# Scratch in PSUM, answers and output in chunks, pairs of edge tiles, and 125-row scatters beside layer zero's experts

## What was changed

- In `bin_slots` for the dst list the one-hot, the product, the accumulated `hi` and the accumulated tile blocks lie in PSUM; the last step of each accumulation writes SBUF. The number of operations is the same.
- The 22 rounds beside layer zero's experts scatter 125 rows (`rows=B`) in place of 128. The other rounds stay at 128.
- `finite_residual` is gone. `take_answers` for one expert a token does its work in five chunks of 1280 columns (`finite_answers`), and POOL issues the last five rounds of scatters behind its 25 gathers, in the same block.
- In layer 3 SP stores the output in five chunks, each as soon as its additions are done; the store's own block is gone.
- `edge_scores` makes the one-hots with four operations, one per tile, and combines tiles in pairs, in a PSUM area of two banks; the mark that pushes padding edges' scores down (field 6) is added to all scores at the end in one operation. The transposed records (`pr`) share a bank with the one-hots.
- `edge_sums` copies the row of numbers to PSUM once, and its one-hots read it there.

```diff
-def scatter_records(pool, m, key, c0, c1, sent):
-
-    pay = records(m, key)
+def scatter_records(pool, m, key, c0, c1, sent, rows=P):
+
+    pay = records(m, key)[:rows]
     for c in range(c0, c1):
         pool.indirect_dma_start(
-            out=m.ldram[key], out_offset=bass.IndirectOffsetOnAxis(ap=m.slots[:, c:c + 1], axis=0),
+            out=m.ldram[key], out_offset=bass.IndirectOffsetOnAxis(ap=m.slots[:rows, c:c + 1], axis=0),
             in_=pay[:, c * PF:(c + 1) * PF], in_offset=None).then_inc(sent, 16)
     pool.wait_ge(sent, 16 * (c1 - c0))
 
 
-def meanwhile(m, rounds):
+def meanwhile(m, rounds, rows=P):
 
     def also(block):
         r0 = m.placed
         m.placed = r0 + rounds
         sent = m.sem("sent")
-        block.gpsimd(lambda pool: scatter_records(pool, m, "dst", r0 * EU, m.placed * EU, sent))
+        block.gpsimd(lambda pool: scatter_records(pool, m, "dst", r0 * EU, m.placed * EU, sent, rows))
...
+        his = blks = None
+        if key == "dst":
+            W["onehot"], W["tmp"], his = (m.psum(n)[:rows, 0:cols] for n in ("onehot", "tmp", "his"))
+            blks = m.psum("blks")[:, 0:NT]
...
-                link(v.tensor_scalar(W["hi"], W["key"], float(B), None, ALU.is_ge))
-                for b in range(2, NBLK if key == "dst" else NBLK + 1):
-                    link(v.scalar_tensor_tensor(W["hi"], W["key"], float(B * b), W["hi"], ALU.is_ge, ALU.add))
+                last = NBLK - 1 if key == "dst" else NBLK
+                his = W["hi"] if his is None else his
+                link(v.tensor_scalar(his, W["key"], float(B), None, ALU.is_ge))
+                for b in range(2, last + 1):
+                    link(v.scalar_tensor_tensor(W["hi"] if b == last else his, W["key"], float(B * b), his, ALU.is_ge,
+                                                ALU.add))
...
-def vector_onehots(v, m, lst, i, g, onehot, hot_ready):
-
-    v.tensor_tensor(onehot[:, ring(g), :], m.cst[:, C_IOTA:C_IOTA + B].unsqueeze(1).broadcast_to([P, EG, B]),
+def tile_onehots(v, m, lst, i, g, onehot, hot_ready):
+
+    for q in range(EG):
+        o = v.tensor_scalar(onehot[:, g * EG + q, :], m.cst[:, C_IOTA:C_IOTA + B],
+                            lst[:, ds(i * RT + (g * EG + q), 1), 1], None, ALU.is_equal)
+    o.then_inc(hot_ready, 1)
+
+
+def vector_onehots(v, numbers, lst, i, g, onehot, hot_ready):
+
+    v.tensor_tensor(onehot[:, ring(g), :], numbers.unsqueeze(1).broadcast_to([P, EG, B]),
...
-    unit_experts(nc, m, l, meanwhile(m, 22) if l == 0 else move_records(m, NT - m.moved) if l == 1 else None)
+    unit_experts(nc, m, l, meanwhile(m, 22, B) if l == 0 else move_records(m, NT - m.moved) if l == 1 else None)
     take_answers(nc, m, l, K)
-    if l == 0:
-        finite_residual(nc, m, m.bufb[:B, 0:XW], meanwhile(m, 5))
...
-        first_added = m.sem("first_added")
+        first_added, second_added, stored, sent = (
+            m.sem(n) for n in ("first_added", "second_added", "stored", "sent"))
...
+                if K == 1:
+                    first, m.placed = m.placed, m.placed + 5
+                    scatter_records(pool, m, "dst", first * EU, m.placed * EU, sent)
+
+            if K == 1:
+                block.vector(finite_answers(m, arrived))
+                return
...
-                            if K == 1:
-                                v.tensor_scalar(got(t, k), got(t, k), w, None, ALU.mult)
-                            else:
-                                add = v.scalar_tensor_tensor(x, got(t, k), w, x, ALU.mult, ALU.add)
-                        if K == 2 and k == 0:
+                            add = v.scalar_tensor_tensor(x, got(t, k), w, x, ALU.mult, ALU.add)
+                        if k == 0:
                             add.then_inc(first_added, 1)
                             v.wait_ge(first_added, g + 1)
+                        else:
+                            add.then_inc(second_added, 1)
+
+            if l == 3:
+                @block.sync
+                def _(sp):
+                    out = m.out.rearrange("(t p) w -> p t w", p=B)
+                    x = m.X[:, :].rearrange("p (t w) -> p t w", w=D)
+                    for g in range(CH):
+                        sp.wait_ge(second_added, g + 1)
+                        sp.dma_start(out[:, g * TU:(g + 1) * TU, :], x[:, g * TU:(g + 1) * TU, :]).then_inc(stored, 16)
+                    sp.wait_ge(stored, 16 * CH)
+
+
+def finite_answers(m, arrived):
+
+
+    big = 3.4028234663852886e38
+    n = TU * D
+    kept, mask = m.bufa[:B, 0:n], m.bufa[:B, n:2 * n].bitcast(I32)
+    limits = m.bufa[:B, 2 * n:2 * n + 2]
+    steps = m.sem("steps")
+
+    def program(v):
+        link = Chain(v, steps).link
+        v.memset(limits[:, 0:1], 1e4)
+        link(v.memset(limits[:, 1:2], -1e4))
+        for g in range(CH):
+            y = m.bufb[:B, g * n:(g + 1) * n]
+            x = m.X[:, g * n:(g + 1) * n]
+            w = m.weight[0][:, g * TU:(g + 1) * TU].unsqueeze(2).broadcast_to([B, TU, D])
+            v.wait_ge(arrived[g], 16 * TU)
+            link(v.memset(kept, 0.0))
+            y3 = y.rearrange("p (t w) -> p t w", w=D)
+            link(v.tensor_tensor(y3, y3, w, ALU.mult))
+            link(v.tensor_tensor(mask, y, y, ALU.is_equal))
+            link(v.copy_predicated(kept, mask, y))
+            for k, test in ((0, ALU.is_gt), (1, ALU.is_lt)):
+                link(v.tensor_scalar(mask, kept, big if k == 0 else -big, None, test))
+                link(v.copy_predicated(kept, mask, limits[:, k:k + 1].broadcast_to([B, n])))
+            link(v.tensor_tensor(x, x, kept, ALU.add))
+
+    return program
...
-        pr, pw, pe_ = ([psum(f"{n}{i}") for i in range(2)] for n in ("pr", "pw", "pe"))
+        pe_ = [psum(f"pe{i}") for i in range(2)]
+        pw = [nc.alloc_psum_tensor(m.name(f"pw{i}"), [P, 2, 512], F32) for i in range(2)]
         pt = [nc.alloc_psum_tensor(m.name(f"pt{i}"), [P, 1024], BF16) for i in range(2)]
+        pr = [pt[i][:, EG * P:].bitcast(F32) for i in range(2)]
...
-                    vector_onehots(v, m, lst, i, g, onehot, hot_ready)
+                    tile_onehots(v, m, lst, i, g, onehot, hot_ready)
 
                 def combine(i, g):
                     s3 = sums[:, ring(g), :]
                     q0 = (g % 2) * EG
                     v.wait_ge(gathered[g], i * (16 * EG) + 16 * EG)
-                    for j in range(g * EG, (g + 1) * EG):
+                    for j in range(g * EG, (g + 1) * EG, 2):
                         q = j % (2 * EG)
-                        tgt = pw[j % 2]
-                        v.wait_ge(spread_done, i * RT + (j + 1))
-                        if j % 2 == 0:
-                            v.wait_ge(enc_done, i * (RT // 2) + (j // 2 + 3))
-                        v.tensor_tensor(enc[:, q, :], enc[:, q, :], tgt[:, 0:D], ALU.mult)
-
-                        v.scalar_tensor_tensor(sums[:, j, :], rows[:, j, D:W], lst[:, ds(i * RT + j, 1), 6],
-                                               tgt[:, D:W], ALU.add, ALU.add).then_inc(combined, 1)
-                    v.wait_ge(combined, i * RT + (g * EG + EG + 2))
+                        tgt = pw[j // 2 % 2]
+                        v.wait_ge(spread_done, i * (RT // 2) + (j // 2 + 1))
+                        v.wait_ge(enc_done, i * (RT // 2) + (j // 2 + 3))
+                        v.tensor_tensor(enc[:, q:q + 2, :], enc[:, q:q + 2, :], tgt[:, :, 0:D], ALU.mult)
+                        v.tensor_tensor(sums[:, j:j + 2, :], rows[:, j:j + 2, D:W], tgt[:, :, D:W],
+                                        ALU.add).then_inc(combined, 1)
+                    v.wait_ge(combined, i * (RT // 2) + (g * 2 + 4))
...
+                a3 = alpha.rearrange("p (t h) -> p t h", h=H)
+                v.wait_ge(scored, RING + GROUPS)
+                v.scalar_tensor_tensor(a3, lst[:, :, 6:7].broadcast_to([P, NT, H]), 0.2, a3, ALU.mult, ALU.add)
...
-                        hold(pe, combined, i * RT + (j + 1))
-                        pe.matmul(pw[j % 2][:, 0:W], onehotT[:, j, :], HB[:, ds(blocks[j % EG] * W, W)], start=True,
-                                  stop=True).then_inc(spread_done, 1)
+                        if j % 2 == 0:
+                            hold(pe, combined, i * (RT // 2) + (j // 2 + 1))
+                        mm = pe.matmul(pw[j // 2 % 2][:, j % 2, 0:W], onehotT[:, j, :],
+                                       HB[:, ds(blocks[j % EG] * W, W)], start=True, stop=True)
+                        if j % 2:
+                            mm.then_inc(spread_done, 1)
...
-        made, hot_ready, turned, lifted = (sem(n) for n in ("made", "hot_ready", "turned", "lifted"))
+        numbers = m.psum("numbers")[:, 0:B]
+        made, numbered, hot_ready, turned, lifted = (
+            sem(n) for n in ("made", "numbered", "hot_ready", "turned", "lifted"))
...
+                v.tensor_copy(numbers, m.cst[:, C_IOTA:C_IOTA + B]).then_inc(numbered, 1)
+                v.wait_ge(numbered, 1)
```

(40 more changed lines are left out.)

## The program it belongs to

```python
# layer 0: two sage layers over (row=src, col=dst), then experts, one per token
neigh = x[col]; agg = segment_sum(neigh, row); deg = max(segment_sum(ones, row), 1)
h = (x + agg / deg) @ W.T + b; ...; silu(hn)
idx = argmax(softmax(x @ gate_w + gate_b)); y_tok = expert[idx](x) * (prob * kept)
y = nan_to_num(y_tok, nan=0.0, posinf=10000.0, neginf=-10000.0)
# layer 1: three graph convolutions with batch norm; experts, two per token
# layer 2: graph attention: the score of an edge is leaky_relu(0.2) of
#          a_src[src] + a_dst[dst] + a term of the edge's attributes; dense experts
# layer 3: graph attention with self loops; experts, two per token
```

## Baseline

| | |
|---|---|
| median of 3 runs | 9967.71 us (9958.26 to 9975.46) |
| profiled execution | 9908.76 us, span 9906.8 us |
| busy: PE, DVE, ACT, POOL | 5003.1, 2871.5, 1792.5, 4336.1 us |
| mean granted TensorE clock | 0.747 |
| DMA | 911.19 MB, mean 92 GB/s |

### One profiled run, no edit

The page is one execution under the profiler, slowest core; times in us unless marked ns, Lnnn a source line. Parts: engine busy times, 40 slices in busy tenths (PEclk is TensorE's granted clock), DMA queues, the critical chain, the costliest instruction groups (busy, mean ns, idle before and its releaser), DMA issues. The chain is left out here.

```text
span 9906.8 us, 75872 instructions
## 1 busy us (share of the span) xinstructions
PE 5003.1 (51%) x16714; PEld 3347.0 (34%) x16715; DVE 2871.5 (29%) x6933; ACT 1792.5 (18%) x4291; POOL 4336.1 (44%) x4478
## 2 busy tenths in 40 slices
PE   0003552553262665367545415477856995444555
PEld 0002332332141333122233314433335674333444
DVE  5615002003004554000100100355566213225711
ACT  0001331331010001133333201122210331101011
POOL 1772665665623664466546562155510002661011
PEclk9999766666586787688776657777778897556777
DMA  0101331331121332066323213344434002564334
GB/s 32 55 10 38 94 91 41 92 93 24 38 80 39 117 115 51 22 182 182 86 79 92 64 53 127 119 141 142 137 116 135 13 13 67 176 178 134 125 131 156
DMA packets 475982, 911.19 MB, mean 92 GB/s; under 512 B 110741, under 2 KB 301247, under 8 KB 472657
## 3 DMA queue, kind: packets, MB, share of 16 engines
q0 software_dynamic: 203712, 476.76, 17.5%
q1 hardware_dynamic: 272017, 431.45, 12.9%
HBM read 713.96 MB, written 193.91 MB: 92 GB/s over the span
## 5 line engine op out<-in xcount | busy, mean ns | idle before, releaser
L797 PE MATMUL ps<-bufb 128*125 128x257 f32 (+2 forms) x3328 | 1413.2, 588 | 1238.4 <-issue 547.6
L665 POOL DMA_INDIRECT bufa<-tablea,list_dst x832 | 821.3, 987 | 1739.9 <-DVEq L2376 1072.7
L665 POOL DMA_INDIRECT bufb<-table,list_dst x1248 | 1180.1, 946 | 869.2 <-issue 349.3
L797 PEld LDWEIGHTS ps<-bufb 128*125 128x125 f32 x3328 | 824.5, 260 | 1826.6 <-issue 1695.2
L665 POOL DMA_INDIRECT bufb<-table,list_src x832 | 786.7, 946 | 463.6 <-issue 233.9
L2679 PE MATMUL ps<-list_src,bufa 128*125 128x264 f32 x1664 | 450.9, 429 | 236.2 <-DVE bufa L698 144.7
L238 POOL DMA_INDIRECT edges_dst<-list_dst,slots x400 | 454.6, 1136 | 252.0 <-issue 121.5
L238 POOL DMA_INDIRECT edges_src<-bufb,slots x391 | 409.7, 1048 | 323.1 <-DVE slots L448 189.4
L278 POOL DMA_INDIRECT edges_sorted<-list_dst,slots x416 | 398.6, 958 | 329.6 <-issue 135.0
L1551 PE MATMUL psy<-bufb,bufa 128*128 128x256 f32 x1536 | 367.1, 395 | 327.6 <-issue 277.1
L1445 POOL DMA_INDIRECT bufb<-answers,small x125 | 120.2, 961 | 793.0 <-PEq L1440 755.8
(11 more groups left out here) (471 smaller groups left out, 8273.4 us busy)
## 6 DMA issues: line engine op xcount, KB each, us to landing
passed<-bufa SPq DMA_DIRECT2D x208, 512.0 KB
bufa<-passed SPq DMA_DIRECT2D x208, 512.0 KB
bufb<-in_L_ffn_W SPq DMA_DIRECT2D x128, 512.0 KB
bufb<-table,list_dst POOLq DMA_INDIRECT x1248
bufb<-in_L_ffn_W SPq DMA_DIRECT2D x16, 1024.0 KB
bufb<-tokens SPq DMA_DIRECT2D x64, 256.0 KB
answers<-bufb SPq DMA_DIRECT2D x64, 256.0 KB
bufb<-table,list_src POOLq DMA_INDIRECT x832
```

What stands on the lines that cost most here:

```text
L665: pool.indirect_dma_start(out=rows(t % RT), out_offset=None, in_=table, in_offset=bass.IndirectOffsetOnAxis(ap=lst[:, t, 0:1].bitcast(I32) ...
L797: pe.matmul(ps[:B, ds(banks.at[j], W)], onehot[:, j, :], rows[:, j, :], start=False, stop=False, skip_group_check=True).then_inc(summed, 1)
```

## On the chip

The kernel now needs 2.8% less time.

| | before | after |
|---|---|---|
| median (range, runs) | 9971.58 us (9958.26 to 9976.74, 4) | 9693.45 us (9691.11 to 9696.79, 4) |
| ratio | | 0.9723, 95% interval 0.9706 to 0.9740 |
| span of the profiled execution | 9906.8 us | 9695.0 us |

The kernel is 278 us faster; 9869 was forecast, 9676 was the time of the first rival.

The account below looks back on a forecast made before the run. Stages end at barriers, so each edit counts at its own stage's end; certain VectorE operations shut POOL out. 18 + 4 + 17 + 21.5 + 27 + 11 = 98.5 us off 9967.7 gave 9869, range 9650 to 9925.

Parts of the forecast that it names:

- B: Layer zero's experts: scatters of 125 rows in place of 128, worth only the rows left out, 4 us.
- rival 1: Layer zero's experts: 125 rows end the issue stall or much of it, 442 to about 245 us, time 9676; 38%.
- rival 2: Layer zero's experts: 125-row scatters become slow on 5 engines, period up to 3.9 us, time 10118; 5%.
- A: Dst binning: scratch in PSUM lets POOL's scatters run less hindered by VectorE, 18 us gained, from 0 to 42.
- C: Layer zero's answers made finite in chunks beside gathers and scatters: next stage starts sooner, 17 us gained.
- D: Last output store in chunks: only a fifth left behind the last addition, 21.5 us gained.
- E: Edge scores: combining tiles in pairs halves PE's wait on VectorE's add; four one-hot operations cost little; 27 us gained.
- F: Edge sums: the one-hot's second input in PSUM stops blocking POOL's gathers, 11 us gained, from 0 to 25.

Follow-up runs that it names:

- r5: Kernel after with 128 rows beside layer zero's experts, each scatter followed on POOL by a 128x160 memset and a wait: 9704.9 us (0.9758).
- r15: Kernel after with every long scatter flood paced (128x160 memset and wait; layer zero's experts keep 125 rows) and dst binning scratch back in SBUF: 9308.4 us (0.9323).
- r7: Kernel after with the scratch of the dst binning back in SBUF, no pauses: 9663.2 us (0.9730).
- r16: Kernel after, floods paced (memset 128x96 at binning and linear layers, 128x224 beside layer one's experts), edge scores' one-hots by one operation: 9202.3 us (0.9285).
- r17: r16 with the one-hots of edge scores made by four operations, as in the kernel after: 9218.6 us (0.9303).
- r1: Kernel after with 128 rows again beside layer zero's experts, nothing else changed: 9863.7 us (0.9922).
- r2: Kernel before with 125 rows beside layer zero's experts and nothing else changed: 9767.2 us (0.9825).
- r6: Kernel after with the 343 scatters beside the dst binning paced by a 128x160 memset and a wait: 9579.2 us (0.9636).

## Review

### Why the prediction was wrong

- **B, step "at an unchanged issue time the rows left out are worth 2.3% of 222, 5 us; I take 4".** This failed. It priced 125 rows at 4 us, and they brought 175 in the stage (448.6 to 273.5). The time of a scatter was not unchanged: 1.18 us in place of 0.96, and at this slower rate the stall of all issue goes. The prediction gave a chance of 38% to rival 1, that the stall goes, and its number was near (9676, with 442 to 245; measured 449 to 273), in part by luck: it kept POOL at 222 us inside the experts' 227, and POOL took 269 and ended the stage. The reason given there, that a few DMA engines leave the others free, isn't needed: r5 has 128 rows and no stall. And the slower scatter of rival 2 was taken for harmful only. It is what helps, and it costs nothing as long as POOL's total stays within the experts' 240 us; here it is over by some 25, which fewer scatters in this stage could still win (not run). A row that could have said it stood in the earlier trace rows: beside the rank loop, POOL held to 1.70 us a scatter went together with a VectorE that ran freely, and behind it, with POOL unhindered, VectorE stood on "issue" ahead of each small operation. The kernel before:

```profile
368.28 0.57 DVE L407 TENSOR_SCALAR bufa<-bufa,cst 125x400 f32<-125x400 f32 x1 [0.43 <-DVE bufa L411]
...
605.99 0.29 DVE L499 TENSOR_SCALAR ohl<-cst,bufa 125x125 bf16<-125x125 f32 x1 [1.16 <-issue]
```

I used it as a loss of POOL's, not as a condition for the others' speed.
- **A, step "what POOL gains the stage gains".** Its scatters end 18.6 us sooner, as forecast (734.52 to 715.92). This step failed too: the stage ended 48 us later in the profile, because at 1.26 us a scatter the loop's turn grows from 3.39 to 11.2 us. The stage is bound by whoever comes last, and VectorE had work left behind the scatters. With the stall paced away the account is right, with 13 us for the forecast 18 (r15). Without a pause A costs 7 to 48 us of the stage, by which execution is compared; what it costs in the median isn't settled, since the ratios of r7 and after don't differ (0.9730 and 0.9723) and r7 is 42 us below r5 on its own chip.
- **C**, forecast 17: 19. VectorE's chunks take 12.6 us (12 forecast), most gathers beside them 1.2 to 2.2 us, the next stage 18.6 nearer to the experts' end (108.1 for 126.7).
- **D**, forecast 21.5: the span ends 7.7 us behind the last addition (7 to 8 forecast).
- **E**, forecast 27: 72. The wait that it aimed at went almost whole (107.9 to 9.8 us), not by half, but that isn't where the 72 us come from. The matmuls of the edge terms took the idle time over (0.2 to 124.2 us), so TensorE stands idle for 164 us of the stage before and 160 after. What fell is its busy time, 642 to 573 us for the same 1768 matmuls (a spread matmul 529 to 489 ns), with the granted clock at 0.74 before and 0.78 after, a mean of stretches at 1.2 and at 2.4 GHz. The prediction had no term for this, and how the pairs bring it about isn't shown. The four one-hots, put at almost nothing, cost 16 to 18 us on one chip (r16, r17).
- **F**, forecast 11: nothing. The gathers' mean fell to 946 as forecast (971), and their idle time rose by as much (230.6 for 212.2). POOL's blocking was not what ended a group.
- The sum of all but B was 94.5 in the forecast. r1, the kernel after but for B, is 92 us below before; that the errors of A, E and F cancel is chance. The whole time then fell by 278 where 98.5 was forecast, and nearly all of the difference is B.

### What to carry to other kernels

When many engines at once show idle time on "issue", look for a flood of small scatters beside them, and slow it down before speeding anything up: an engine that is not late can be the one that delays all others. Making a queue's engine faster is a gain only if nothing else depends on its being slow; the earlier trace rows looked like the same loss, and only one of them was. Of these small scatters, POOL's time for one goes with the rows in one share, so look at how the row count divides: 128 and 126 rows are cheap, 125 costs a quarter more, and 127 two and a half times as much. Where a wait goes away, look at the engine's idle time in the whole stage: it may only have moved to the next line. And a stage that falls in or out of the stall from one execution to the next makes one profile a poor base for a sum.

### What the runs showed of the hardware

- Scatters of 32-byte rows issued at one in 1.26 us slow the instruction issue of the other engines several times over: a matmul of the experts then comes each 2.8 us with 0.59 of work in it (before, from 2647 on), VectorE stands 5.04 us ahead of a one-hot, and SP takes 1.40 us to issue a DMA that takes it 0.33 otherwise. ScalarE mostly waits for the others there, and once, at 2623 in the profile of before, 9.81 us on "issue". At one in 1.38 the stall is there in part. At one in 1.49 it is hardly there or not: layer zero's experts never showed it, layer one's took 284 to 302 us at that rate. SP beside layer one's experts, in the kernel after:

```profile
5761.38 1.40 SPq L1570 DMA_DIRECT2D bufb<-in_L_ffn_b  x1
...
5942.67 0.33 SPq L1570 DMA_DIRECT2D bufb<-in_L_ffn_b  x1
```

- The DMA share is 0.08 meanwhile. Gathers, which take POOL as long (946 ns and 0.30), left TensorE busy for 642 of 806 us beside them, but there were only 416 of them, one in 1.9 us, so whether gathers at 1.26 would stall the others is not shown. What it is that overflows, the runs don't show.
- A whole kernel can have two rates through it: binning in SBUF ended at 863 us in two profiles and at 900 in a third (r2), with the same code.
- The one-hot of edge sums took 670 ns with the row of numbers in PSUM and 674 in SBUF (r2): where this operand lies costs nothing. Where the result goes does: the one-hot of the rank loop takes 0.64 us into PSUM (r6) and 0.43 into SBUF (r15), and a turn 3.46 us for 3.25.
- Operations with two SBUF operands hold POOL up: a 128-row scatter took 7.45 us across such a compare, and gathers took 971 ns in the mean beside the SBUF form of the one-hots and 946 beside the PSUM form. The Trainium skill ("SBUF — State Buffer", section "Who interferes with whom") infers that such an operation didn't stall descriptor generation; the 7.45 us are against that. Its rule that VectorE with at most one SBUF input, outside the 2-port modes, doesn't contend agrees with the 0.96 us of the scatters beside the rank loop in PSUM.
